# Diagonal Gram tiles of a graph layer: one product fewer, its transpose added by GpSimd and VectorE

**Trace summary.** How to read it: one execution, slowest core, us unless ns; L and a number is a source line. 1 busy time by engine, 2 the same in 40 slices (tenths; PEclk the granted TensorE clock), 3 DMA queues, 4 the chain that set the end, 5 groups by cost and what they waited for, 6 DMA issues and landing times.

```text
span 1265.6 us, 19921 instructions
## 1 busy us (share of the span) xinstructions
PE 1247.8 (99%) x7603; PEld 663.3 (52%) x7603; DVE 835.1 (66%) x2050; ACT 543.8 (43%) x801; POOL 282.7 (22%) x591
## 2 busy tenths in 40 slices
PE   7999999999999999999999999999999999999998
PEld 4465544655446554555446454465544655446653
DVE  5456876477755777467864677737876477753785
ACT  4335355344534445353462535525355254532331
POOL 3213231221403223031230313213221131400000
PEclk9999999999999999999999999999999999999999
DMA  6015388354874359652695528844488355970157
GB/s 249 1 34 105 88 185 185 106 113 98 187 178 114 92 103 209 161 115 63 141 205 159 100 63 169 198 122 104 84 177 197 97 108 99 200 180 24 50 107 193
DMA packets 335520, 163.33 MB, mean 129 GB/s; under 512 B 300608, under 2 KB 300608, under 8 KB 335424
## 3 DMA queue, kind: packets, MB, share of 16 engines
q1 hardware_dynamic: 335424, 162.05, 55.7%
HBM read 71.30 MB, written 16.78 MB: 70 GB/s over the span
## 4 chain that ended last, share of the span: by engine, by line
PE 89%; DVE 4%; ACT 2%; DMA 2%; issue 2%; POOL 0%; SPq 0%; POOLq 0%; ACTq 0%; DVEq 0%
PE bank L1014 65%; PE bank L1158 22%; PE bank L1060 1%; PE bank L1001 1%; ACT mask_l L716 1%; ACT mask_g L716 1%; PE bank L1129 0%; DMA tri<-in_L_gnn_W_O_dram 0%; DVE mask_g L863 0%; DMA hT<-kn 0%; DVE mask_g L852 0%; DVE zT L753 0%; DVE mask_l L852 0%; DMA adjm<-in_adj_dram 0%; DVE mask_l L863 0%
## 5 line engine op out<-in xcount | busy, mean ns | idle before, releaser
L1014 PE MATMUL bank<-zT 128*128 128x128 f16 (+3 forms) x3456 | 380.1, 272 | 1.3 <-ACT rows L666 1.3
L1014 PE MATMUL bank<-hT,W 128*128 128x512 f16 x1536 | 341.1, 379 | 0.0
L1014 PEld LDWEIGHTS bank<-zT 128*128 128x128 f16 x3456 | 258.2, 98 | 123.6 <-ACT rows L666 1.5
L1158 PE MATMUL bank<-v,KT 128*128 128x512 f16 x1152 | 256.2, 379 | 0.4 <-DMA KT<-rows 0.3
L1014 PEld LDWEIGHTS bank<-hT,W 128*128 128x128 f16 x1536 | 150.0, 98 | 179.5 <-issue 0.6
L558 POOL COPY plane<-tri 128x256 uint16<-128x256 uint16 (+3 forms) x182 | 144.3, 829 | 285.7 <-DMA planeT<-plane 218.8
L1158 PEld LDWEIGHTS bank<-v,KT 128*128 128x128 f16 x1152 | 112.4, 98 | 136.6 <-issue 2.0
L721 ACT ACTIVATE mask_l<-mask_l,wr 128x1024 f32<-128x1024 f32 x64 | 73.6, 1150 | 233.2 <-DVE wr L872 233.2
L1014 PE MATMUL bank<-W,hT 128*128 128x512 f16 x768 | 170.3, 379 | 0.0
L753 DVE TENSOR_TENSOR zT<-bank,zT 128x512 f16<-128x512 f32 x128 | 87.5, 688 | 94.6 <-ACT zT L587 94.5
L920 DVE SCALAR_TENSOR_TENSOR tri<-bank,col,rows 128x512 f32<-128x512 f32 (+3 forms) x160 | 92.9, 588 | 68.2 <-PE bank L1014 68.0
(11 more groups left out here) (109 smaller groups left out, 1051.8 us busy)
## 6 DMA issues: line engine op xcount, KB each, us to landing
adjm<-in_adj_dram SPq DMA_DIRECT2D x64, 512.0 KB, 3.9
xr<-in_x_dram SPq DMA_DIRECT2D x64, 256.0 KB, 2.9
out_dram<-xr SPq DMA_DIRECT2D x64, 256.0 KB, 2.4
KT<-in_x_dram SPq DMA_DIRECT2D x56, 256.0 KB, 3.4
v<-in_x_dram SPq DMA_DIRECT2D x4, 512.0 KB, 11.7
tri<-in_L_gnn_W_O_dram SPq DMA_DIRECT2D x1, 1024.0 KB, 5.6
tri<-in_L_gnn_W_V_dram SPq DMA_DIRECT2D x1, 1024.0 KB, 8.2
tri<-in_L_gnn_W_lang_dram SPq DMA_DIRECT2D x1, 1024.0 KB, 11.1
```

The source lines that it names most:

```text
L1014: last = nc.tensor.matmul(dst, lhs(pl), rhs(pr), start=at == 0, stop=at == n - 1)
L1158: last = nc.tensor.matmul(product_bank(i, last_batch)[:, :], KT_of[i % KN][:, pl, j, :], v[:, pr, j, :], start=at == 0, stop=at == T * len ...
```

**Timings so far.**

| what | before |
|---|---|
| time, median of 3 runs | 1269.7 us (1266.42 to 1269.72) |
| the profiled execution: its time, its span | 1267.32 us, 1265.6 us |
| TensorE busy, share of the span | 1247.8 us, 99% |
| VectorE busy | 835.1 us, 66% |
| ScalarE busy | 543.8 us, 43% |
| GpSimd busy | 282.7 us, 22% |
| TensorE granted clock, mean | 1.00 |
| chain that ended last: TensorE, VectorE, ScalarE, DMA | 89%, 4%, 2%, 2% |

**Task.**

```python
# x: (8, 1024, 512) float32, adj: (1024, 1024) float32, W_*: (512, 512) float32
h = jnp.maximum(_layernorm(x), 0.0)
z_l = jnp.einsum('bnd,ed->bne', h, W_lang)
z_g = jnp.einsum('bnd,ed->bne', h, W_grav)
v = jnp.einsum('bnd,ed->bne', h, W_V)
zn = z_l / jnp.maximum(norm(z_l), EPS)
A_l = jnp.maximum(einsum('bnd,bmd->bnm', zn, zn), 0.0) * not_eye
sq = jnp.sum(z_g * z_g, axis=-1, keepdims=True)
d2 = jnp.maximum(sq + swapaxes(sq, -1, -2) - 2.0 * einsum('bnd,bmd->bnm', z_g, z_g), 0.0)
A_g = jnp.exp(-d2 / (2.0 * sigma * sigma)) * not_eye
K = w_l * row_stochastic(A_l * adj) + (1.0 - w_l) * row_stochastic(A_g * adj)
out = x + einsum('bne,de->bnd', einsum('bnm,bmd->bnd', K, v), W_O)
```

**Patch.** Of each diagonal tile TensorE makes the high x high pass in the bank of before, and the high x low pass in a second bank. ScalarE copies both into SBUF. TensorE transposes the second one (in float32, against the identity) back into its bank, one group of four tiles later than it made it, the last group's after the second "v" product. GpSimd adds the high x low part to the diagonal tiles, VectorE its transpose. The squared norms are taken after that, so part of them comes after the first and the second "v" subtraction of VectorE. The four copies of a bank by ScalarE become one of 512 elements. The eight tiles of a matrix are paired otherwise among its two banks, so that one access pattern reaches four of them.

```diff
@@
 L, G = 0, 1
 
 PASSES = ((HI, HI), (HI, LO), (LO, HI))
+EQUAL, CROSS = ((HI, HI),), ((HI, LO),)
 
 
 def gnn_kernel(nc, x, adj, w_lang, w_grav, w_v, w_o, gate_logit, log_sigma, out):
@@
         bank = [ctx.enter_context(nc.psum_tensor(f"bank{i}", [P, BANK], F32)) for i in range(8)]
         ring_bank, raw_bank, kv_bank = bank[0:PM], bank[PM:PM + 3], bank[PM + 3]
         colT_bank = kv_bank
+        cross_bank = bank[:PM - 1:-1]
         product_banks = {False: [kv_bank] + raw_bank[::-1], True: [kv_bank, raw_bank[2]]}
 
 
@@
         full = {k: sem(f"{k}_full") for k in ("diag", "v", "row", "off", "h", "z")}
         hi_ready = {k: sem(f"{k}_hi") for k in ("v", "h", "z")}
         lo_ready = {k: sem(f"{k}_lo") for k in ("v", "h", "z")}
+        cross_full, cross_copied, turned = sem("cross_full"), sem("cross_copied"), sem("turned")
+        diag_added, diag_whole = sem("diag_added"), sem("diag_whole")
         diag_copied, row_copied, off_done = sem("diag_copied"), sem("row_copied"), sem("off_done")
         sq_ready, nrm_ready = sem("sq_ready"), sem("nrm_ready")
         colpart_ready, colT_full, colT_ready = sem("colpart_ready"), sem("colT_full"), sem("colT_ready")
@@
 
             at = tile_at(i, j) * P
             return tri[:, m, at:at + n * P]
+
+        def diag_tiles(k):
+
+            m, i0 = k * HB // T, k * HB % T
+            return [i0 + (i if i0 < T // 2 else HB - 1 - i) for i in range(HB)]
+
+        def diag_at(k):
+
+            m, tiles = k * HB // T, diag_tiles(k)
+            first, step = tile_at(tiles[0], tiles[0]), tile_at(tiles[1], tiles[1]) - tile_at(tiles[0], tiles[0])
+            return tri[:, m, :].rearrange("p (t f) -> p t f", t=TILES)[:, first:first + (HB - 1) * step + 1:step, :]
+
+        def cross_at(k):
+
+            return mask_l[:, 1 + k // HALF, k % HALF * BANK:(k % HALF + 1) * BANK]
+
+        def four(ap):
+
+            return ap.rearrange("p (i f) -> p i f", i=HB)
 
         def masked(m, i):
 
@@
                     ins.then_inc(planes_ready, 1)
 
             def batch(b, last):
-                pool.wait_ge(sq_ready, nth(1, b, 0))
+                for k in range(DG):
+                    pool.wait_ge(cross_copied, nth(DG, b, k))
+                    pool.wait_ge(diag_copied, nth(DG, b, k))
+                    nc.gpsimd.tensor_tensor(diag_at(k), diag_at(k), four(cross_at(k)), ALU.add).then_inc(diag_added, 1)
+                pool.wait_ge(sq_ready, nth(2, b, 0))
                 nc.gpsimd.tensor_tensor(nrm[:, :], sq[:, L, :], half_pos[:, :], ALU.pow).then_inc(nrm_ready, 1)
                 if not last:
                     steps[0] = 0
@@
 
                 for k in range(DG):
                     act.wait_ge(full["diag"], nth(DG, b, k))
-                    m, i0 = k * HB // T, k * HB % T
-                    for i in range(HB):
-                        ins = nc.scalar.activation(tri_at(m, i0 + i, i0 + i, 1), where["diag", k][0][:, i * P:(i + 1) * P], ACT.Copy)
-                    ins.then_inc(diag_copied, 1)
+                    nc.scalar.activation(diag_at(k), four(where["diag", k][0][:, :]), ACT.Copy).then_inc(diag_copied, 1)
+                    act.wait_ge(cross_full, nth(DG, b, k))
+                    nc.scalar.activation(cross_at(k), cross_bank[k][:, :], ACT.Copy).then_inc(cross_copied, 1)
                 if not last:
                     make_h(b + 1, 0, xl[:, 0, :])
                 for kind, k in order(last)[DG:]:
@@
                 where = RING[last]
                 steps[1] = 0
 
-                for m in (L, G):
-                    for i in range(T):
-                        if i % HB == 0:
-                            dve.wait_ge(diag_copied, nth(DG, b, (m * T + i) // HB))
+                def add_turned(k):
+
+                    dve.wait_ge(diag_added, nth(DG, b, k))
+                    dve.wait_ge(turned, nth(DG, b, k))
+                    nc.vector.tensor_tensor(diag_at(k), four(cross_bank[k][:, :]), diag_at(k), ALU.add).then_inc(diag_whole, 1)
+
+                def squares(k):
+
+                    m = k * HB // T
+                    dve.wait_ge(diag_whole, nth(DG, b, k))
+                    for i in diag_tiles(k):
                         ins = nc.vector.scalar_tensor_tensor(masked(m, 0)[:, i * P:(i + 1) * P], tri_at(m, i, i, 1), 1.0, ident[:, :], ALU.mult, ALU.mult,
                                                              accum_out=sq[:, m, i:i + 1])
-                    if m == L:
+                    if k % 2 == 1:
                         ins.then_inc(sq_ready, 1)
+
+                add_turned(0)
+                for k in range(1, DG - 1):
+                    add_turned(k)
+                    squares(k - 1)
                 if not last:
                     statistics(0, b)
                     statistics(1, b)
                 low("v", b, 0, where["v", 0][0])
+                add_turned(DG - 1)
+                squares(DG - 2)
 
                 dve.wait_ge(nrm_ready, nth(1, b, 0))
                 link(nc.vector.tensor_scalar(nrm[:, :], nrm[:, :], wun[:, L:L + 1], EPS, ALU.mult, ALU.max), b)
                 link(nc.vector.reciprocal(nrm[:, :], nrm[:, :]), b)
                 nc.vector.tensor_scalar(col[:, L, :], nrm[:, :], wun[:, L:L + 1], None, ALU.mult)
+                low("v", b, 1, where["v", 1][0])
+                squares(DG - 1)
+                dve.wait_ge(sq_ready, nth(2, b, 1))
                 link(nc.vector.tensor_scalar_mul(col[:, G, :], sq[:, G, :], 0.5), b)
-                low("v", b, 1, where["v", 1][0])
 
                 C = 2 * T
                 rest = col[:, :, :].rearrange("p m t -> p (m t)")
@@
                 kind, k, back = before
                 pe.wait_ge(FREED[kind], nth(COUNT[kind], batch_of(kind, b) + back, k))
 
-            def product(dst, pairs):
-
-                n = len(pairs) * len(PASSES)
+            def product(dst, pairs, passes=PASSES):
+
+                n = len(pairs) * len(passes)
                 at = 0
                 for lhs, rhs in pairs:
-                    for pl, pr in PASSES:
+                    for pl, pr in passes:
                         last = nc.tensor.matmul(dst, lhs(pl), rhs(pr), start=at == 0, stop=at == n - 1)
                         at += 1
                 return last
@@
                                               lambda p, c=c: W[2][:, p, c, :]) for c in range(KC)])
                 last.then_inc(full["v"], 1)
 
-            def gram(m, i, j, n, dst):
+            def gram(m, i, j, n, dst, passes=PASSES):
                 return product(dst, [(lambda p, c=c: zT[m][:, p, c, i * P:(i + 1) * P],
-                                      lambda p, c=c: zT[m][:, p, c, j * P:(j + n) * P]) for c in range(KC)])
+                                      lambda p, c=c: zT[m][:, p, c, j * P:(j + n) * P]) for c in range(KC)], passes)
 
             def transpose_weights(w, k, where):
                 for c in range(KC):
@@
                                 last = transpose(raw[:, q * P:(q + 1) * P], tri_at(m, j + q, i, 1))
                             last.then_inc(raw_full, 1)
 
+                def turn(k):
+
+                    pe.wait_ge(cross_copied, nth(DG, b, k))
+                    for i in range(HB):
+                        last = transpose(cross_bank[k][:, i * P:(i + 1) * P], cross_at(k)[:, i * P:(i + 1) * P])
+                    last.then_inc(turned, 1)
+
                 for kind, k in order(last_batch):
                     if (kind, k) == ("v", last_before_rows(last_batch)):
                         pe.wait_ge(colpart_ready, nth(1, b, 0))
@@
                         m, i0 = k * HB // T, k * HB % T
                         if i0 == 0:
                             pe.wait_ge(lo_ready["z"], nth(ZT, b, (m + 1) * ZT // 2 - 1))
-                        for i in range(HB):
-                            last = gram(m, i0 + i, i0 + i, 1, bank_[:, i * P:(i + 1) * P])
+                        tiles = diag_tiles(k)
+                        for i, t in enumerate(tiles):
+                            last = gram(m, t, t, 1, bank_[:, i * P:(i + 1) * P], EQUAL)
                         last.then_inc(full["diag"], 1)
+                        if b > 0:
+                            pe.wait_ge(out_ready, nth(T, b - 1, T // 2 + k))
+                        else:
+                            pe.wait_ge(wall_ready, 3)
+                        for i, t in enumerate(tiles):
+                            last = gram(m, t, t, 1, cross_bank[k][:, i * P:(i + 1) * P], CROSS)
+                        last.then_inc(cross_full, 1)
+                        if k > 0:
+                            turn(k - 1)
+                    if (kind, k) == ("v", 1):
+                        turn(DG - 1)
                     if kind == "v":
                         if k == 0:
                             pe.wait_ge(wt_lo, 3 * KC)
```

**Effect.** Change in run time: +0.62%.

| | before | after |
|---|---|---|
| time, median of 5 runs | 1269.7 us (1266.42 to 1269.88) | 1275.9 us (1275.2 to 1277.78) |
| span of the profiled execution | 1265.6 us | 1274.2 us |
| TensorE busy, share of the span | 1247.8 us, 99% | 1238.3 us, 97% |

The ratio is 1.0062, with a 95% interval of 1.0044 to 1.0079: the change makes the kernel slower, by 0.6%. By the diff and the timeline it does so after the first.

The account below looks back on a forecast made before the run. TensorE, busy for 99% of the span, was taken to bound the kernel. A gain of 5 us over seven batches and a loss of about 1 us in the last gave -4 to -5 us: 1265 us, between 1257 and 1272.

Parts of the forecast that it names:

- TensorE's saving: TensorE, per batch: 64 fewer diagonal matmuls save 3.6 us, 16 float32 transposes cost 1.7; net 1.9, about 15 over 8.
- When TensorE asks for the table: Before the fifth "v" product: TensorE would want the norm table at 551.5, the table coming near 552.6; stall 1.1 us.
- The longer stretch from the first "v" subtraction to the table: VectorE: one more 512-element add (0.65 us) and two groups of four squares lengthen the 3.05 us by about 2.4.
- I put the gain at 1.5 us: VectorE's stretch to the table starts 1.5 us earlier: next batch's statistics precede half the squares, though GpSimd's power begins later.
- 0.7 us is left; in seven batches that is 5 us: After the 1.1 us stall for the table, 0.7 us of TensorE's 1.9 us saving remains per batch; 5 us over seven.
- The first and the last batch: Last batch needs the table one product earlier, so loses about 1 us; the other seven together gain 5 us.
- The way to a slower kernel: GpSimd's four adds well over 1.5 us each delay power and factors; stall past 2.5 us a batch: 1275 us; slower 0.15.

**Why the prediction was wrong.**

It said 1265 us, 5 us faster; measured were 1275.9 us, against 1269.7 before. Times "after the start" are counted from the first diagonal matmul of a batch, in the fourth of eight batches where no other is named.

**The main cause.** TensorE's program is 1.81 us a batch shorter, but TensorE has to wait for the norm table and takes it 21.06 us after the start, as before (21.08). In a run of the same TensorE program without the adds it takes it at 19.27. The loss of 1.79 us is 1.62 us of idle time and the overlap of some 0.17 us with the matmuls ahead that a wait gives up. The cause is where VectorE's last turned add and eight of its squares stand: behind its first "v" subtraction, for which VectorE idles 2.93 us. With only their order changed, and all work kept, TensorE took the table at 19.28, and the kernel took 1259.77 us. Behind the table comes a second loss: in the seven batches but the last, ScalarE's copy of the spread norms is late, and the off-diagonal tiles begin 12.44 us after the table instead of 11.40. The new order took back 0.47 us of this 1.04 and left 0.57.

**TensorE's saving: right.** Predicted were 1.9 us a batch and about 15 us in all, from the pace of the diagonal matmuls and of the transposes. The run without adds shows 1.81 us in the six middle batches, 1.07 in the first and 1.70 in the last, 13.6 us together, and a median 15.8 us lower.

**When TensorE asks for the table: right.** Predicted was 551.5 in the clock of the trace before, 19.3 us after the start (its own terms give 551.4), measured were 19.27. The wait that it expected there is there, too.

**The longer stretch from the first "v" subtraction to the table: right.** Predicted were 3.05 + 2.4 us; measured were 559.02 - 553.56 = 5.46 us, 2.41 more.

**"I put the gain at 1.5 us": mis-sized.** This was how much earlier the stretch would start. It started 15.53 us after the start instead of 16.43, so only 0.90 us earlier. What the prediction left out is that GpSimd's adds hold up VectorE. A square that begins while GpSimd adds takes 0.97 us instead of 0.28, and one such square stands on the chain, so the power began 11.06 us after the start. With GpSimd's adds left out it began at 10.37, the stretch started at 14.84, 1.59 us earlier than before, and the table came 0.68 us earlier. By the Trainium skill, page "SBUF — State Buffer", section "Who interferes with whom", a VectorE instruction with two inputs in SBUF contends with a GpSimd instruction that reads SBUF; the trace agrees for GpSimd's add, at 0.69 us a square. It does not show it for GpSimd's power of 128 x 8 values, beside which squares kept 0.28 to 0.30 us. Thereby the table was 1.5 us later than before and not 0.9, TensorE lost 1.79 us a batch at it and not 1.1, and "0.7 us of the 1.9 is left" became 0.02 us.

**"0.7 us is left; in seven batches that is 5 us": the step that failed most.** It ended the sum at the table. Behind it VectorE also takes the statistics from which the next batch's h is made, and ScalarE copies the norms for the off-diagonal tiles in between. Before the change these statistics started 0.49 us ahead of the table's use, and the copy came just in time. After it they started 1.05 us behind it, and the off tiles began 12.44 us after the table instead of 11.40. Over seven batches this is 7.0 us, which alone turns the forecast gain of 5 us into a loss. That the late statistics make the copy late is read from the traces; no edit moved them alone.

**The first and the last batch.** The last was forecast to lose 1 us, which is wrong in sign: from the start to the table it took 17.77 us, against 18.49 before, a gain of 0.72 us, out of 1.70 that the run without adds has there (16.79). The first, forecast to gain like the others, lost 0.70 us (21.78 against 21.08); TensorE waits there 0.53 us for ScalarE's copy ahead of its first transposes, in the run without adds too.

**The way to a slower kernel** was named as GpSimd adds of well over 1.5 us. They took 1.27 us in this batch (1.30 in the mean). The time was slower without it.

**What stays open.** The spans of the two profiled executions are 8.6 us apart: 7.0 us at the off-diagonal tiles, next to nothing at the table, and 2.1 us before the first diagonal stage. There, 16 float32 matmul records of the weight product took 9.12 us instead of 7.11. The run without adds shows 9.47 us, the three other experiments, with the same instructions there, 7.10 to 7.11. The granted clock was 1.00 in each 2 us of it. So the same instructions show it or not; what it is was not found, nor in how many of the runs without a profile it stands. The medians are 6.2 us apart. And after the new order the first "v" subtraction comes only 0.73 us earlier than before the change, where TensorE takes the table 1.80 us earlier. That this leaves the 0.57 us at the off-diagonal tiles follows from the rows but was not tested; nor was the new order together with the layernorm factors ahead of the power, which alone brought the kernel to 1269.83 us.

**What to carry to other kernels.**

Work that is moved off the bounding engine has to be placed by what the receiving engine waits for. The same add and eight squares cost 16 us more behind a wait of VectorE than ahead of it, where they filled its idle time. A sum of such a change has to be carried on beyond the first wait: in this kernel, where all engines work in fixed orders, VectorE was late for the table and, behind it, with the statistics. And a stage that ends "just in time" before a change (here the copy for the off tiles) is to be counted as having no slack at all, though no wait shows in the profile.

**What the runs showed of the hardware.**

A VectorE square (two SBUF inputs, float32, 128 x 128) that began during a GpSimd add on SBUF took 0.97 us instead of 0.28. The changed kernel, its fourth batch (start us, length us, engine, line, operation):

```profile
544.71 1.27 POOL L589 TENSOR_TENSOR tri<-tri,mask_l 128x512 f32<-128x512 f32 x1 [0.96 <-ACT mask_l L674]
545.16 0.97 DVE L925 SCALAR_TENSOR_TENSOR mask_l<-tri,ident 128x128 f32<-128x128 f32 x1
```

The square ended 0.15 us after the GpSimd instruction (546.13 against 545.98), and so did the next held one (548.36 against 548.21). All 16 held squares of this trace ended 0.14 or 0.15 us after the add; in the first batch two of them began later within it and took 0.74 and 0.84 us. So what such a square takes depends on when the add ends. VectorE's own add, with one input in PSUM, ran beside the same GpSimd add in its usual time (544.55, 0.69 us). And beside GpSimd's power of 128 x 8 values a square was not held. In the kernel with the layernorm factors ahead of the power:

```profile
547.92 1.65 POOL L595 TENSOR_TENSOR nrm<-sq,half_pos 128x8 f32<-128x8 f32 x1
...
549.09 0.28 DVE L928 SCALAR_TENSOR_TENSOR mask_g<-tri,ident 128x128 f32<-128x128 f32 x1
```

In the mean of the group the hold shows clearly; groups by form of the kernel after (count, busy us, mean ns, idle):

```profile
L925 DVE SCALAR_TENSOR_TENSOR mask_l<-tri,ident 128x128 f32<-128x128 f32 x64 | 25.4, 448 | 0.0
...
L925 DVE SCALAR_TENSOR_TENSOR mask_g<-tri,ident 128x128 f32<-128x128 f32 x64 | 14.7, 286 | 0.0
```

The squares of matrix G (`mask_g`) meet no GpSimd add and keep their 286 ns; one in four of those of L (`mask_l`) does, and the mean of them is 448 ns.
